# A recommender layer on 8 cores: Gram turned in two parts, two low halves on GpSimd, weight transfers of 256 KB

## The diff under test

The transfers of weights that took two 512-column chunks at once are split in one transfer per chunk; the first of the two is issued when piece n - 4 has landed, the second when piece n - 3 has. The Gram is transposed in two parts, fields 0 to 8 and 9 to 25, the first block of pairs is split in two to fit, and steps of the tail move. The `w_lo` of pieces 26 and 28 is made by GpSimd.

```diff
-                       (26, "X", 0), (27, "X", 1), (27, "X", 2)], key=lambda step: step[0])
+                       (25, "X", 0), (27, "X", 1), (28, "X", 2)], key=lambda step: step[0])
...
-                      [(23, "G", 0), (24, "G", 1), (26, "G", 2), (26, "G", 3), (26, "S", 0), (26, "R", 0),
-                       (26, "X", 0), (28, "X", 1), (29, "X", 2)], key=lambda step: step[0])
+                      [(23, "G", 0), (24, "G", 1), (25, "G", 2), (25, "G", 3), (25, "S", 0),
+                       (26, "X", 0), (27, "S", 1), (28, "X", 1), (29, "X", 2)], key=lambda step: step[0])
...
+POOL_LOW = [26, 28]
+SPLIT_AT = 9
...
-    return [(0, 13, [(13, 1, 0), (13, 0, 1)]),
+    return [(0, 13, [(SPLIT_AT, 1, 0), (13, 0, 1)]),
+            (SPLIT_AT, 13, [(13 - SPLIT_AT, 1, 0), (13, 0, 1)]),
...
         def low_made(engine, n):
-            engine.wait_ge(w_lo_done, split_so_far(n))
+            by_pool = sum(m <= n for m in POOL_LOW)
+            if n in POOL_LOW:
+                engine.wait_ge(w_lo_pool, by_pool)
+            else:
+                engine.wait_ge(w_lo_done, split_so_far(n) - by_pool)
...
             for n, (k, cs) in enumerate(PIECES):
-                if n >= IN_FLIGHT:
-                    piece_loaded(sp, n - IN_FLIGHT)
...
+                for c in cs:
+
+                    behind = IN_FLIGHT + 1 if c == cs[0] and len(cs) > 1 else IN_FLIGHT
+                    if n >= behind:
+                        piece_loaded(sp, n - behind)
+                    half, first = divmod(COL[c], HALF_WIDTH)
+                    from_w1 = w1[k, half, :, first:first + WIDTH[c]]
+                    to = slice(COL[c], COL[c] + WIDTH[c])
...
+                    elif k < KT - 1:
+                        sp.dma_start(w_raw[:, raw_slot(k), to], from_w1).then_inc(w_in[raw_slot(k)][cs[0] // 2], 16)
...
+            for n in POOL_LOW:
+                high_made(pool, n)
+                low_w(nc.gpsimd, n).then_inc(w_lo_pool, 1)
...
             def split_w(n):
-                if PIECES[n][0] == 0:
+                if PIECES[n][0] == 0 or n in POOL_LOW:
                     return
...
-            def turn_gram(_):
-                dve.wait_ge(gram_act, SETS)
-                dve.wait_ge(gram_dve, SETS)
-                nc.vector.transpose(square[:].rearrange("p (j i) -> p j i", i=QUAD),
-                                    gram[:].rearrange("p m j -> p j m")).then_inc(turned, 1)
...
+            def turn_gram(half):
+                if half == 0:
+                    dve.wait_ge(gram_act, SETS)
+                    dve.wait_ge(gram_dve, SETS)
+                fields = slice(0, SPLIT_AT) if half == 0 else slice(SPLIT_AT, FIELDS)
+                nc.vector.transpose(square[:, QUAD * fields.start:QUAD * fields.stop].rearrange("p (j i) -> p j i",
+                                                                                                i=QUAD),
+                                    gram[:, :, fields].rearrange("p m j -> p j m")).then_inc(turned, 1)
+                dve.wait_ge(turned, half + 1)
```

More of the change, by code:

```diff
@@ L198, in build_program @@
         w_lo_done = sem("w_lo_done")
+        w_lo_pool = sem("w_lo_pool")
         w_used = sem("w_used")
@@ L246, in piece_loaded @@
             if k == 0:
-                engine.wait_ge(w_in_first[cs[0] // 2], 16)
+                engine.wait_ge(w_in_first[cs[0] // 2], 16 * len(cs))
             elif k < KT - 1:
-                engine.wait_ge(w_in[raw_slot(k)][cs[0] // 2], 16 * ((k - 1) // RAW + 1))
+                engine.wait_ge(w_in[raw_slot(k)][cs[0] // 2], 16 * len(cs) * ((k - 1) // RAW + 1))
             else:
@@ L289, in _ @@
                     low_made(sp, PIECE_OF[k - RAW, cs[0]])
[L290 to L300, removed]
+                for c in cs:
[5 more added lines that the diff above has]
+                    to = slice(COL[c], COL[c] + WIDTH[c])
+                    if k == 0:
+                        sp.dma_start(w_first[:, to], from_w1).then_inc(w_in_first[cs[0] // 2], 16)
+                    elif k < KT - 1:
+                        sp.dma_start(w_raw[:, raw_slot(k), to], from_w1).then_inc(w_in[raw_slot(k)][cs[0] // 2], 16)
+                    else:
+                        sp.dma_start(w_raw[0:LAST_LOADED, raw_slot(k), to], from_w1[0:LAST_LOADED, :]
+                                     ).then_inc(w_in_last[cs[0]], 16)
             sp.dma_start(w2b[:], w2.broadcast_to([P, HID])).then_inc(w2_in, 16)
@@ L550, in pick @@
                 nc.vector.tensor_copy(bass.AP(row.tensor, at, [row.ap[0]] + to), right).then_inc(tail_done, 1)
-            def turn_gram(_):
-                dve.wait_ge(gram_act, SETS)
-                dve.wait_ge(gram_dve, SETS)
-                nc.vector.transpose(square[:].rearrange("p (j i) -> p j i", i=QUAD),
-                                    gram[:].rearrange("p m j -> p j m")).then_inc(turned, 1)
[L557 to L564, removed]
+            def turn_gram(half):
[7 more added lines that the diff above has]
+                dve.wait_ge(turned, half + 1)
+                if half == 0:
+                    dve.wait_ge(dense_in, 16)
+                first = picks_before(0)
+                for n in range(first) if half == 0 else range(first, len(pair_blocks())):
                     pick(n)
@@ L583, in _ @@
             nc.vector.memset(tail[:, DENSE:DENSE + 1], 1.0)
-            in_order(VECTOR_STEPS, {"D": turn_group, "L": low_group, "G": read_pairs, "S": turn_gram, "R": pick_rest,
+            in_order(VECTOR_STEPS, {"D": turn_group, "L": low_group, "G": read_pairs, "S": turn_gram,
                                     "X": low_tail, "W": split_w})
```

## The computation

```python
sparse_embed = emb_tables[field_idx[None, :], x_sparse]      # (B, 26, 64)
z = sparse_embed.reshape(B, N_FIELDS * K)
gram = jnp.einsum('bik,bjk->bij', sparse_embed, sparse_embed)
inner = gram[:, iu, ju]                                      # 325 pairs
dnn_in = jnp.concatenate([x_dense, z, inner], axis=-1)       # (B, 2002)
h = jax.nn.relu(dnn_in @ w1 + b1)                            # w1: 2002 x 2002
out = jax.nn.sigmoid(h @ w2 + b2)
```

## Baseline

| what | before |
|---|---|
| time, median of 3 runs (lowest to highest) | 85.23 us (83.51 to 85.47) |
| time of the profiled execution | 84.45 us |
| its span on the slowest core | 82.6 us |
| PE busy | 67.8 us (82%) |
| DVE busy | 53.2 us (64%) |
| ACT busy | 41.6 us (50%) |
| POOL busy | 28.7 us (35%) |
| DMA | 18.09 MB, mean 219 GB/s, 6040 packets |
| weight transfers of 512 KB, issue to landing | 6.1 us |
| gathers, issue to landing | 5.7 us |

### One profiled run, no edit

One profiled execution on the slowest core, in us unless ns is written; L12 is line 12 of the kernel. 1 busy time (PEld: TensorE's weight loads), 2 busy tenths in 40 slices (PEclk: granted clock), 3 DMA queues, 4 the chain that ended last, 5 costly groups with the idle time before them and its releaser, 6 DMA issues.

```text
span 82.6 us, 898 instructions; the slowest of 8 cores (79.7 to 82.6 us)
## 1 busy us (share of the span) xinstructions
PE 67.8 (82%) x284; PEld 47.0 (57%) x284; DVE 53.2 (64%) x100; ACT 41.6 (50%) x69; POOL 28.7 (35%) x31
## 2 busy tenths in 40 slices
PE   0599739930599999999999839999998986899990
PEld 0243124400478888888886426875977853658860
DVE  5910007327690877867764866665879999879970
ACT  6000036054744284385578199478699605397001
POOL 0087736246883478088787600000000000000000
PEclk9999995697556999999999996599999999999999
DMA  0796999878999888997999899968799866920000
GB/s 6 83 286 168 358 275 190 270 256 265 210 220 233 270 143 295 310 248 250 322 248 202 290 314 333 292 157 337 186 257 367 331 107 186 380 112 0 0 0 0
DMA packets 6040, 18.09 MB, mean 219 GB/s; under 512 B 1267, under 2 KB 1364, under 8 KB 6036
## 3 DMA queue, kind: packets, MB, share of 16 engines
q1 hardware_dynamic: 5204, 17.19, 68.8%
q0 software_dynamic: 832, 0.85, 7.2%
HBM read 18.04 MB, written 0.00 MB: 218 GB/s over the span
## 4 chain that ended last, share of the span: by engine, by line
DMA 49%; DVE 24%; ACT 10%; issue 5%; POOL 4%; PE 4%; SPq 1%; ACTq 0%; DVEq 0%
DMA w_raw<-w 33%; DVE w_lo L265 14%; DMA z<-emb,idx 9%; DMA by_row<-w 6%; ACT w_hi L431 5%; POOL z L322 4%; DVE weighed L575 3%; DVE gram L535 3%; ACT by_row L456 2%; DVE square L555 2%; PE sums L390 2%; PE side L359 1%; ACT x_hi L442 1%; DVE x_turned L521 1%; PE side L417 1%
## 5 line engine op out<-in xcount | busy, mean ns | idle before, releaser
L265 DVE TENSOR_TENSOR w_lo<-w_raw,w_hi 128x1024 fp32r<-128x1024 f32 (+3 forms) x32 | 35.6, 1135 | 23.9 <-ACT w_hi L431 23.9
L431 ACT CAST w_hi<-w_raw 128x1024 fp32r<-128x1024 f32 (+3 forms) x32 | 30.5, 978 | 9.0 <-DMA w_raw<-w 9.0
L322 POOL DMA_INDIRECT z<-emb,idx x24 | 26.0, 1084 | 14.2 <-DMA w_raw<-w 9.6
L390 PE MATMUL sums<-w_hi,x_hi 128*128 128x512 f32 (+3 forms) x60 | 21.6, 437 | 6.3 <-ACT x_hi L442 4.3
L390 PE MATMUL sums<-w_lo,x_hi 128*128 128x512 f32 (+3 forms) x60 | 20.4, 418 | 0.4 <-DVE w_lo L265 0.3
L390 PE MATMUL sums<-w_hi,x_lo 128*128 128x512 f32 (+3 forms) x60 | 20.0, 411 | 0.0
L390 PEld LDWEIGHTS sums<-w_hi,x_hi 128*128 128x128 f32 (+1 forms) x60 | 11.0, 203 | 10.1 <-ACT x_hi L442 5.1
L390 PEld LDWEIGHTS sums<-w_lo,x_hi 128*128 128x128 f32 (+1 forms) x60 | 11.8, 204 | 4.7 <-DVE w_lo L265 2.5
L390 PEld LDWEIGHTS sums<-w_hi,x_lo 128*128 128x128 f32 (+1 forms) x60 | 12.2, 203 | 2.6
L412 PE MATMUL sums<-ident 128*128 128x512 f32 x8 | 6.7, 1014 | 3.1 <-DVE ident L507 3.1
L442 ACT CAST x_hi<-x_turned 128x128 fp32r<-128x128 f32 x12 | 3.0, 295 | 9.3 <-DVE x_turned L521 9.3
(11 more groups left out here) (34 smaller groups left out, 28.9 us busy)
## 6 DMA issues: line engine op xcount, KB each, us to landing
w_raw<-w SPq DMA_DIRECT2D x14, 512.0 KB, 6.1
w_raw<-w SPq DMA_DIRECT2D x14, 489.0 KB, 6.0
w2b<-w SPq DMA_DIRECT2D x1, 1001.0 KB, 5.9
w_raw<-w SPq DMA_DIRECT2D x3, 192.0 KB, 3.9
by_row<-w SPq DMA_DIRECT2D x1, 512.0 KB, 5.2
by_row<-w SPq DMA_DIRECT2D x1, 489.0 KB, 7.9
z<-emb,idx POOLq DMA_INDIRECT x24, 5.7
w_raw<-w SPq DMA_DIRECT2D x1, 174.8 KB, 3.9
```

The source lines that it names most:

```text
L265: return compute.tensor_tensor(w_lo[0:rows_of(k), split_slot(k), columns(n)], w_raw[0:rows_of(k), raw_slot(k), columns(n)], w_hi[0:rows_of ...
L322: pool.indirect_dma_start(out=z[:, g, m, :], out_offset=None, in_=emb, in_offset=bass.IndirectOffsetOnAxis(ap=idx[:, at:at + 1], axis=0), ...
L390: last = nc.tensor.matmul(sums[c][:, 0:WIDTH[c]], x[0:rows, k - 1, :], w[0:rows, split_slot(k), COL[c]:COL[c] + WIDTH[c]], start=False, st ...
L431: nc.scalar.copy(w_hi[0:rows_of(k), split_slot(k), columns(n)], w_raw[0:rows_of(k), raw_slot(k), columns(n)]).then_inc(w_hi_done, 1)
```

## Measured

New time over old: 1.0434, so slower.

| what | before | after |
|---|---|---|
| time, median of 4 runs (lowest to highest) | 84.43 us (83.51 to 85.47) | 88.03 us (87.16 to 88.65) |
| time of the profiled execution | 84.45 us | 88.23 us |
| its span on the slowest core | 82.6 us | 86.4 us |
| mean of the spans of the 8 cores | 80.6 us | 84.4 us |
| DMA rate from 10 to 50 us, mean of the 8 cores | 266 GB/s | 250 GB/s |

The kernel became slower: the ratio is 1.0434, with a 95% interval of 1.0359 to 1.051. The 85.23 us from which the forecast started are the median of three of the four executions before.

What follows compares the result with a forecast made beforehand. The prediction took transfers to bound the kernel to about 50 us and TensorE after. Gains of 0.9 us in the tail and 0.3 us in the front, 1.2 of 85.23 us, gave 84.1 us, range 82.2 to 85.9.

Steps and rivals of the forecast that it cites:

- transfers pace the kernel to about 50 us and TensorE after it: Whole kernel: DMA engines 0.86 to 0.98 busy set the pace to about 50 us, then TensorE works almost without a break.
- the front: Stretch paced by transfers: smaller transfers and half a piece more in flight raise no bandwidth; 0.3 us gain, as much risk.
- an unlikely slower kernel of 86.5 us: GpSimd takes 4 us a piece or holds VectorE up, and gathers land later; slower by over 2% given 0.13.
- gathers may land later behind a fuller queue: In the front: the risk set beside the 0.3 us gain, and as large.
- The Gram's part of the tail: VectorE's first transposes: 9 fields in 0.63 us, not 26 in 1.82; 1.2 us leave the path, Gram reads 1.15 us earlier.
- piece 26 would start 1.3 us earlier: TensorE's tail: first tail tile ready during piece 25, so piece 26 starts at about 67.9 instead of 69.26.
- the 0.9 us of the tail: Tail: low product of piece 28 starts at 73.2, not 74.12, after GpSimd's subtraction gives back some of 1.3 us.
- the 2.4 that was estimated: GpSimd's subtraction of piece 28: at least 1.2 us for 1024 columns, scaled from a memset; twice that with two operands.
- the ways to a slower kernel: GpSimd at 4 us a piece or holding VectorE up, with later gathers behind more half-size packets; slower by over 2%: 0.13.

## Looking back

### Why the prediction was wrong

The main cause: the weights came in packets of 2 KB instead of 4 KB. The kernel is paced by its transfers for its first 50 us and more, and with packets of half the size the DMA engines moved 250 GB/s from 10 to 50 us where they had moved 266 (mean of the 8 cores, one profile each), 6% less; the time went from 84.43 to 88.03 us, a ratio of 1.0434. With packets of 2 KB in the old transfers of 512 KB, for which `w1` was laid out anew in DRAM, the kernel took 91.69 us beside 85.85 for the kernel before on the same chip, a ratio of 1.068; with the new transfers of 256 KB but packets of 4 KB, every transfer taking every second partition, it took 86.52 us, a ratio of 1.006.

- The forecast said that transfers pace the kernel to about 50 us and TensorE after it. That was right. Of the 3.8 us between the two profiled spans, 3.5 had been lost when TensorE came out of the Gram products (at 67.05 us, 63.51 before). As a mean of the 8 cores, VectorE turned the last gathered block of the input at 55.6 us, 51.9 before.
- The forecast gave the front, the stretch paced by transfers, 0.3 us of gain, on the ground that smaller transfers and half a piece more in flight raise no bandwidth where the engines are 0.9 busy. This is the step that failed: up to the end of the Gram products 3.5 us were lost. The forecast put the cost of the smaller packets at nothing, as if a busy engine moved as many bytes in packets of either size, and named packets of half the size only as a way to an unlikely slower kernel of 86.5 us, through late gathers. In the traces' records the median packet of 4,096 B takes 159 ns (before) and the median packet of 2,048 B 84 ns (before and after), so the same 4 KB cost 168 ns, 6% more; by the means of the weight packets, which are longer than the medians, 210 ns before and 114 ns after, 9% more. The rate fell by 6%. Where the engines are the limit, that is time lost: 6% of the 40 us from 10 to 50 is about 2.5 us of the 3.5, by this estimate; the rest is not accounted for.
- That gathers may land later behind a fuller queue named a real effect and the wrong cost. Gathers did take longer, 6.5 us at the median instead of 5.7. But with packets of 4 KB and the same amount in flight they took 6.8 us, and the kernel lost nothing that can be measured; and with the half piece in flight taken away and the packets left at 2 KB the ratio stayed at 1.049. So the extra amount in flight is not what cost the time.
- The Gram's part of the tail was right in its mechanism. The first part was to turn in 0.63 us and took 0.76; counted from the start of piece 23, the first tail tile was transposed 2.2 us earlier.
- That piece 26 would start 1.3 us earlier failed, and with it the 0.9 us of the tail: counted from the start of piece 23, piece 26 began after 6.03 us (5.75 before), and the low product of piece 28 after 11.07 us (10.61 before), 0.5 us later instead of 0.9 earlier. GpSimd's subtraction took 2.43 and 2.00 us, near the 2.4 that was estimated, though the doubling behind that estimate was a guess. What the forecast left out of its sum is that it stops VectorE, which it named only among the ways to a slower kernel: the `w_lo` of piece 25 took 2.70 us instead of 1.2 and ended 1.04 us after GpSimd had ended, and TensorE waited 1.39 us for it. The second subtraction on GpSimd also began late, 9.0 us after the start of piece 23 where the forecast had 7.3, since `w_hi` of piece 28 was not ready. The Trainium skill, in "SBUF — State Buffer", section "Who interferes with whom", says that a VectorE instruction with two SBUF inputs contends with a GpSimd instruction that reads SBUF, and that the later one blocks wholly; the trace agrees, in the changed kernel and in the one with the tail alone (2.70 us beside 2.43 us again).
- The tail as a whole was small: with the loads of before and only the tail changed, the kernel took 85.36 us beside 84.60, with ranges that overlap.

The records of the traces of both kernels also show a cost for each packet, whatever its size. The median packet of 4 B takes 9 ns, of 2,048 B 84 ns, of 4,096 B 159 ns and of 8,008 B 304 ns: about 9 ns a packet, and 75 ns for every 2,048 B. The change has 3,840 more weight packets; at 9 ns each, over 16 engines, they are 2.2 us, by this estimate. What the engine does in these 9 ns, no run here shows. That the loss is greater (1.068) when the two packets of a partition lie in different blocks of DRAM than when they come in transfers of their own (1.049, with the same amount in flight) stays open as well; the two ratios come from different chips and their intervals, 1.0576 to 1.0783 and 1.0364 to 1.0615, overlap a little. The rates, too, differ between executions: with the loads of before and only the tail changed it was 258 GB/s, not 266, and on one chip 260 with packets of 4 KB and 239 with packets of 2 KB.

### What to carry to other kernels

When a stage is paced by DMA engines that are 0.9 busy, as here, ask first what a change does to the contiguous run that each partition gets, and only then what it does to the size of transfers or to how many are in flight. To cut a transfer in two, here columns were the wrong place (2 KB runs, 5% slower), the first and second 64 partitions a worse one (13% slower), and every second partition was free. A subtraction of two SBUF tiles moved to GpSimd is off VectorE's list but not off its time, if VectorE has such a subtraction to do while it runs.

### What the runs showed of the hardware that was not expected

- Transfers to 64 neighbouring partitions hold the DMA at 214 to 215 GB/s on the slowest core with its engines wholly busy (up to 226 GB/s on six others, 239 on one); the same bytes to every second partition run at 253 GB/s from 10 to 50 us on the slowest core of that run.
- The number of transfers cost nothing that can be measured: 30 more of them, each issued by SyncE and each with its own end, at a ratio of 1.006 (0.9951 to 1.017).
- A packet costs about 9 ns besides its bytes (medians in the kernels before and after: 9 ns for 4 B, 84 for 2,048 B, 159 for 4,096 B).
- GpSimd subtracts 128x1024 float32 in 2.00 us where VectorE is mostly idle, in 2.43 us where VectorE works beside it, and holds a VectorE subtraction of two SBUF tiles back until it is done (2.7 us instead of 1.2, on every core of both kernels that have it).
